# Graph layer with gathered rows: tiles of 121 edges in chunks of eight, in place of tiles of 128 in chunks of four

### What does this kernel compute?

```python
row, col = src, dst                    # 400,000 edges, dst sorted, 12,500 nodes of 128 features
h = relu(layernorm(x))
m_in = concat([h[row], edge_attr], 1)  # 128 + 64 features
messages = relu(m_in @ msg_w1 + msg_b1) @ msg_w2 + msg_b2
aggregated = segment_sum(messages, col, 12500)
u = relu(concat([h, aggregated], 1) @ upd_w1 + upd_b1)
out = x + u @ upd_w2 + upd_b2
```

### What was edited?

A tile holds 121 edges in place of 128, so 400,000 edges take 3,306 tiles and gathers in place of 3,125, in 137 blocks of 24 tiles and a last one of 18. Each gather moves 121 rows onto 121 partitions; they are spread over 11 DMA engines by the change's own description. A chunk is eight tiles in place of four with a window of 80 nodes in place of 64: three windows, three additions and products of 240 columns per block in place of six, six and 384. The three bases of a block are loaded into registers together. The attributes are laid out so that one block's are one contiguous run per partition; the last tiles are filled up with destinations of -1. Slots, order of the stages and the number of tiles in a block stay.

```diff
+EDGES = 121
-TILES = 4
-PAIR = 2 * TILES
+PAIR = 8
 PAIRS = 3
-WINDOW = 64
+WINDOW = 80
...
 def slot_rows(j):
-    return rows[:, j] if j < SLOTS // 2 else rows_late[:, j - SLOTS // 2]
+    return rows[0:EDGES, j] if j < SLOTS // 2 else rows_late[0:EDGES, j - SLOTS // 2]
...
 def gather(source, j, tiles):
     for t in range(tiles):
         pool.indirect_dma_start(slot_rows(j)[:, t, :], None, source,
-            bass.IndirectOffsetOnAxis(index[:, j, t:t + 1], 0))
+            bass.IndirectOffsetOnAxis(index[0:EDGES, j, t:t + 1], 0))
...
 return pe.matmul(columns(j, q, PAIR)[:, t * D:(t + 1) * D],
-                 attrs[half * K_ATTR:(half + 1) * K_ATTR, j % 2, q, e * P:(e + 1) * P],
+                 attrs[half * K_ATTR:(half + 1) * K_ATTR, j % 2, start:start + EDGES],
...
 for t in range(tiles):
-    c, e = q * 2 + t // TILES, t % TILES
-    last = pe.matmul(seg[:, j % 2, c * WINDOW:(c + 1) * WINDOW], slot_rows(j)[:, q * PAIR + t, :],
-                     mask[:, j % 2, c, e, :], start=(e == 0), stop=(e == TILES - 1 or t == tiles - 1))
+    last = pe.matmul(seg[:, j % 2, q * WINDOW:(q + 1) * WINDOW], slot_rows(j)[:, q * PAIR + t, :],
+                     mask[:, j % 2, q, t, :], start=(t == 0), stop=(t == tiles - 1))
...
 def update_sums(i, j):
-    width = chunks_of(b) * WINDOW
+    width = pairs_of(b) * WINDOW
...
 def accumulate(i, j):
-    for c in range(chunks_of(b)):
-        base = dve.value_load(base_row[0:1, bass.ds(b * BASES + c, 1)], min_val=0, max_val=N - 1)
+    registers = [dve.alloc_register(f"base{c}_of_{site}") for c in range(pairs_of(b))]
+    dve.load(registers, base_row[0:1, bass.ds(b * BASES, pairs_of(b))])
+    for c in range(pairs_of(b)):
+        base = bass.RuntimeValue.of_register_unchecked(registers[c], min_val=0, max_val=N - 1)
```

More of the change, by code:

```diff
@@ L1 @@
+import itertools
 import math
@@ L26 @@
 ROWS = 4
-BASES = 8
+BASES = 4
 EPS = 1e-5
@@ L41, in gnn_layer @@
     BLOCKS = src.shape[0]
-    K_ATTR = attr_last.shape[0]
+    K_ATTR = w_attr.shape[0]
     TILES_LAST = src_last.shape[1]
@@ L45, in gnn_layer @@
     LAST = BLOCKS
-    CHUNKS = -(-ALL_TILES // TILES)
+    PAIRS_LAST = -(-TILES_LAST // PAIR)
+    CHUNKS = BLOCKS * PAIRS + PAIRS_LAST
+    COLUMNS = PAIR // 2 * EDGES
     NP = N // (ROWS * UNROLL * 5)
@@ L57, in gnn_layer @@
     DP = dst_rows.shape[0]
[L58 removed]
+    DT = dst_rows.shape[1] // EDGES
     CUT = [(0, NP // 16 * 16), (NP // 16 * 16, NP)]
[L61 to L63 removed]
+    assert D == P and EARLY < SLOTS // 2 and TILES_LAST <= TILES_B and DP * DT >= ALL_TILES
+    assert GROUPS % UNROLL == 0 and GBODIES > 4 and NP <= P and NP * J == N and UNROLL <= DT
     table = nc.dram_tensor("table", (N, D), F32, kind="Internal").ap()
[L66 removed]
+    firsts = nc.dram_tensor("firsts", (1, DP * DT), F32, kind="Internal").ap()
     x_rows = x.rearrange("(g p r) d -> p g r d", p=NP, r=ROWS)
@@ L81, in gnn_layer @@
     REST = range(len(FINISH), GROUPS)
-    assert FINAL in FINISH.values() and len(REST) == 1
+    assert FINAL in FINISH.values() and len(REST) <= 2
     with ExitStack() as ctx:
@@ L149, in gnn_layer @@
                    x_all[0:NP, (J - ROWS) * D:J * D].rearrange("p (r d) -> p r d", r=ROWS)]
-        base_row = h_space[0:1, PAIR * P:PAIR * P + (BLOCKS + 1) * BASES].bitcast(I32)
-        h_t = attrs[:, :, :, :].rearrange("p s q e -> p (s q e)")[:, 0:UNROLL * ROWS * NP].rearrange("p (k e) -> p k e", k=UNROLL)
+        spot = 2 * ROWS * D
+        base_row = h_space[0:1, spot:spot + (BLOCKS + 1) * BASES].bitcast(I32)
+        spot += (BLOCKS + 1) * BASES
+        part = h_space[:, spot:spot + 2 * PAIRS * WINDOW].rearrange("p (s w) -> p s w", s=2)
+        part_wide = h_space[:, spot:spot + WIDE]
+        spot += 2 * PAIRS * WINDOW
+        mask_sum = h_space[0:EDGES, spot:spot + 2 * PAIRS * WINDOW].rearrange("p (s w) -> p s w", s=2)
+        assert PAIR * P <= 2 * ROWS * D and WIDE <= 2 * PAIRS * WINDOW
+        h_t = attrs[:, :, :].rearrange("p s e -> p (s e)")[:, 0:UNROLL * ROWS * NP].rearrange("p (k e) -> p k e", k=UNROLL)
         table_out = rows[0:NP, SLOTS // 2 - 1].rearrange("p t d -> p (t d)")[:, 0:UNROLL * ROWS * D]\
@@ L247, in gnn_layer, with last_one @@
                   (b_upd2_bc[:, :], b_upd2.to_broadcast([P, D]))]
+        def last_one(b):
+            return isinstance(b, int) and b == LAST
         def tiles_of(b, q):
-            return TILES_LAST if isinstance(b, int) and b == LAST else PAIR
-        def chunks_of(b):
-            return -(-TILES_LAST // TILES) if isinstance(b, int) and b == LAST else CHUNKS_B
+            return min(PAIR, TILES_LAST - q * PAIR) if last_one(b) else PAIR
         def pairs_of(b):
-            return 1 if isinstance(b, int) and b == LAST else PAIRS
+            return PAIRS_LAST if last_one(b) else PAIRS
         def pair_slot(j, q):
@@ L287, in exists @@
             b = block_of(i, j)
-            return not isinstance(b, int) or 0 <= b < LAST or (b == LAST and q == 0)
+            return not isinstance(b, int) or 0 <= b < LAST or (b == LAST and q < PAIRS_LAST)
         def rounds_of(i):
@@ L332, in _ @@
             store_table(0)
-            sp.dma_start(index[:, EARLY:SLOTS, :], src[EARLY:SLOTS].rearrange("b p t -> p b t")).then_inc(index_next_loaded, 16)
-            for p, q in ((0, DP // 16 * 16), (DP // 16 * 16, DP)):
-                sp.dma_start(dst_tiles[p:q], dst_rows[p:q]).then_inc(dst_loaded, 16)
+            sp.dma_start(index[0:EDGES, EARLY:SLOTS, :], src[EARLY:SLOTS].rearrange("b p t -> p b t")).then_inc(index_next_loaded, 16)
+            sp.dma_start(dst_tiles, dst_rows).then_inc(dst_loaded, 16)
             store_table(1)
@@ L458, in attr_loaded_for @@
             def attr_loaded_for(i, j):
-                last = exists(i, j) and isinstance(i, int) and block_of(i, j) == LAST
-                pe.wait_ge(attr_loaded[j % 2], (i * (SLOTS // 2) + j // 2) * 16 + (32 if last else 16))
+                pe.wait_ge(attr_loaded[j % 2], (i * (SLOTS // 2) + j // 2) * 16 + 16)
             def attr_product(i, j, q, t, stop):
-                half, e = t // TILES, t % TILES
+                half, e = t // (PAIR // 2), t % (PAIR // 2)
+                start = q * COLUMNS + e * EDGES
                 return pe.matmul(columns(j, q, PAIR)[:, t * D:(t + 1) * D],
-                                 attrs[half * K_ATTR:(half + 1) * K_ATTR, j % 2, q, e * P:(e + 1) * P],
+                                 attrs[half * K_ATTR:(half + 1) * K_ATTR, j % 2, start:start + EDGES],
                                  w_attr_sb[half * K_ATTR:(half + 1) * K_ATTR, :], start=True, stop=stop)
@@ L474, in attr_products @@
                 need(pe, summed, b * PAIRS + (q - 1))
-                order = sorted(range(tiles_of(b, q)), key=lambda t: (t % TILES, t))
-                for t in order:
+                for t in sorted(range(tiles_of(b, q)), key=lambda t: (t % (PAIR // 2), t)):
                     last = attr_product(i, j, q, t, True)
@@ L528, in update_sums @@
                 pe.matmul(spare[:, 0:width], w_both[:, :], part[:, j % 2, 0:width], start=True, stop=False)
-                pe.matmul(spare[:, 0:width], bias_both[:, :], mask_sum[:, j % 2, 0:width], start=False, stop=True)\
+                pe.matmul(spare[:, 0:width], bias_both[0:EDGES, :], mask_sum[:, j % 2, 0:width], start=False, stop=True)\
                     .then_inc(seg_ready, 1)
@@ L547, in wide_sums @@
                     for t in range(tiles):
-                        pe.matmul(spare[:, 0:WIDE], bias_both[:, :], mask_wide[:, t, :], start=(t == 0), stop=False)
+                        pe.matmul(spare[:, 0:WIDE], bias_both[0:EDGES, :], mask_wide[:, t, :], start=(t == 0), stop=False)
                     pe.wait_ge(wide_copied, s * WINDOWS + w + 1)
@@ L633, in edge_loops @@
                 update_sums(*behind(*one, 1))
-                hidden_sums(*one, 2)
-                hidden_sums(*two, 0)
+                for q in range(1, PAIRS_LAST):
+                    hidden_sums(*(one, two)[(q + 1) // PAIRS], (q + 1) % PAIRS)
+                    attr_products(*two, q)
+                for q in range(PAIRS_LAST, PAIRS_LAST + 2):
+                    hidden_sums(*(one, two)[(q + 1) // PAIRS], (q + 1) % PAIRS)
                 update_sums(*one)
@@ L643, in _ @@
             pe.wait_ge(rel_max_made, 1)
-            pe.matmul(spare[0:1, 0:P], rel_max[:, :], identity[:, :], start=True, stop=True).then_inc(rel_max_turned, 1)
+            pe.matmul(spare[0:1, 0:EDGES], rel_max[0:EDGES, :], identity[0:EDGES, 0:EDGES], start=True, stop=True).then_inc(rel_max_turned, 1)
             pe.wait_ge(update_made, after(GROUPS - 1))
@@ L810, in bound @@
             def bound(piece):
-                tiles = DT // UNROLL
-                dve.tensor_reduce(firsts_sb[:, piece * tiles:(piece + 1) * tiles],
-                                  dst_tiles[:, piece * tiles * P:(piece + 1) * tiles * P].rearrange("p (t e) -> p t e", t=tiles),
```

(101 more changed lines are left out.)

108 lines of the change are left out of this document (53 added, 55 removed).

### What does the profiler show before the change?

One profiled execution on the slowest core, in us unless ns is written; L12 is line 12 of the kernel. 1 busy time (PEld: TensorE's weight loads), 2 busy tenths in 40 slices (PEclk: granted clock), 3 DMA queues, 4 the chain that ended last, 5 costly groups with the idle time before them and its releaser, 6 DMA issues.

```text
span 5316.0 us, 42448 instructions
## 1 busy us (share of the span) xinstructions
PE 2684.1 (50%) x13796; PEld 2187.0 (41%) x13796; DVE 1421.6 (27%) x1983; ACT 537.2 (10%) x629; POOL 2952.7 (56%) x3133
## 2 busy tenths in 40 slices
PE   3347545454544545455454544545455454545557
PEld 2235444343443434344343443434344443434446
DVE  2313222222222222222222222222222222222226
ACT  2211000000000000000000000000000000001112
POOL 5544656556565555656556565655656565565550
PEclk6655656565565655556565565656556565555557
DMA  5311222222222222212222222222222222222221
GB/s 124 97 35 48 68 58 66 60 64 61 57 66 59 65 61 63 61 57 67 60 64 61 57 67 58 66 60 63 61 57 67 58 66 60 63 71 79 78 79 50
DMA packets 188107, 343.13 MB, mean 65 GB/s; under 512 B 73910, under 2 KB 74998, under 8 KB 187482
## 3 DMA queue, kind: packets, MB, share of 16 engines
q0 software_dynamic: 100000, 205.00, 14.4%
q1 hardware_dynamic: 79457, 121.83, 7.5%
q10 hardware_dynamic: 8406, 13.14, 0.8%
HBM read 326.93 MB, written 12.81 MB: 64 GB/s over the span
## 4 chain that ended last, share of the span: by engine, by line
PE 47%; issue 45%; another core or an unknown queue 4%; DVE 2%; ACT 1%; ACTq 0%; DVEq 0%; DMA 0%; SPq 0%
PE pre L465 21%; PE seg L512 18%; PE spare L528 4%; PE spare L529 2%; PE pre L487 1%; PE spare L562 1%; DVE space L988 0%; ACT rows L730 0%; ACT h_space L680 0%; DVE rows L949 0%; PE pre L496 0%; DMA space<-firsts 0%; DVEq L1022 0%; DVE x_all L949 0%
## 5 line engine op out<-in xcount | busy, mean ns | idle before, releaser
L465 PE MATMUL pre<-w_attr_sb,attrs 64*128 64x128 f32 x6250 | 1180.3, 378 | 2142.1 <-issue 2079.7
L388 POOL DMA_INDIRECT rows<-table,index x1517 | 1434.5, 946 | 1205.2 <-issue 568.3
L388 POOL DMA_INDIRECT x_all<-table,index x1536 | 1449.1, 943 | 1013.0 <-issue 660.3
L465 PEld LDWEIGHTS pre<-w_attr_sb,attrs 64*128 64x128 f32 x6250 | 886.4, 264 | 2397.8 <-issue 2320.9
L512 PE MATMUL seg<-space,rows 128*128 128x64 f32 x3178 | 544.9, 336 | 119.4 <-issue 116.3
L512 PEld LDWEIGHTS seg<-space,rows 128*128 128x128 f32 x3178 | 528.0, 253 | 172.3 <-issue 152.9
L949 DVE TENSOR_TENSOR x_all<-pre,x_all 128x1024 f32<-128x1024 f32 x192 | 229.4, 1220 | 1246.8 <-remote 1156.2
L512 PE MATMUL seg<-space,x_all 128*128 128x64 f32 x3072 | 507.2, 327 | 96.3 <-issue 93.1
L512 PEld LDWEIGHTS seg<-space,x_all 128*128 128x128 f32 x3072 | 487.8, 243 | 135.8 <-issue 117.1
L949 DVE TENSOR_TENSOR rows<-pre,rows 128x1024 f32<-128x1024 f32 (+1 forms) x190 | 226.3, 1218 | 1162.9 <-remote 1086.4
L718 ACT ACTIVATE rows<-rows 128x1024 f32<-128x1024 f32 x199 | 209.9, 1055 | 2278.3 <-DVE rows L949 1791.1
(11 more groups left out here) (78 smaller groups left out, 682.5 us busy)
## 6 DMA issues: line engine op xcount, KB each, us to landing
attrs<-in_attr SPq DMA_DIRECT2D x130, 768.0 KB
x_all<-table,index POOLq DMA_INDIRECT x1536
rows<-table,index POOLq DMA_INDIRECT x1517
table<-rows SPq DMA_DIRECT2D x25, 224.0 KB
h_space<-in_x ACTq DMA_DIRECT2D x13, 224.0 KB
out<-h_space ACTq DMA_DIRECT2D x13, 224.0 KB
x_all<-in_x ACTq DMA_DIRECT2D x12, 224.0 KB
out<-x_all ACTq DMA_DIRECT2D x12, 224.0 KB
```

Source lines behind the costliest of these rows:

```text
L388: pool.indirect_dma_start(slot_rows(j)[:, t, :], None, source, bass.IndirectOffsetOnAxis(index[:, j, t:t + 1], 0))\
L465: return pe.matmul(columns(j, q, PAIR)[:, t * D:(t + 1) * D], attrs[half * K_ATTR:(half + 1) * K_ATTR, j % 2, q, e * P:(e + 1) * P], w_att ...
```

### How long did it take before?

| | us |
|---|---|
| median of three runs | 5316.06 (5313.32 to 5318.82) |
| profiled execution | 5317.76 |
| its span in the profile | 5316.0 |
| TensorE matmul busy / weight loads busy | 2684.1 / 2187.0 |
| GpSimd busy, 3,133 instructions | 2952.7 |
| VectorE busy | 1421.6 |
| ScalarE busy | 537.2 |

### What did the forecast say?

It took GpSimd's gather phase, not DMA bandwidth, to set the period: 134.8 blocks of 33.8 us, 4556 us, with 362 us for start and end, less 10 us, give 4908, stated as 4930 us, between 4450 and 5490.

### What happened to the run time?

The kernel needs nearly the same time, 0.48% more.

The changed kernel took 5338.33 us (5334.06 to 5352.3), the kernel before, run beside it, 5314.51 us (5312.58 to 5318.82). The ratio is 1.0048, 95% interval 1.0037 to 1.0059: slower by half a per cent. The profiled execution has a span of 5337.6 us and a mean granted clock of 0.559.

A forecast was written before the change was run, and what follows sets the result against it.

The forecast's parts named there:

- the gather phase of GpSimd sets the period: Per block: 24 gathers, about 29.7 us, then a 9.3 us wait, repeating after 38.95 us; DMA bandwidth does not bound.
- the price of a gather: GpSimd's gather of 121 rows over 11 engines: 1.18 us by rows, 0.86 us by engines, 1.02 us taken.
- the predicted block of 33.8 us: Edge stage: 24.5 us of gathers plus 9.3 us of pause; 134.8 such blocks make 4556 us.
- the prediction's sum, 4908 us: Whole kernel: edge stage 4556 us, 362 us for start and end, less 10 us; written as 4930 us.
- the chunk of eight was taken for 10 us: TensorE: narrower block products take 120 us, wider windows add perhaps 80 us; half shows at most, 10 us subtracted.
- as the prediction hoped: Fewer engines per gather might end TensorE's issue stall, leaving only GpSimd's stream: about 4500 us.
- The other side that it named: Gathers still cost 1.25 us, the stall stays, 134.8 blocks of 38 us: 5480 us; chance of slower 0.35.
- the 362 us: Start and end of the kernel, left after 127.2 blocks of 38.95 us, 4954 us, in the kernel before.
- The break-even period of 36.8 us: GpSimd's block period at which the changed kernel would be neither faster nor slower: 36.8 us.

The follow-up runs named there:

- the kernel with 248 instructions: Changed kernel with tiles of 128 and six additions of 40 columns, the three bases of a block loaded together: 5302.3 us, ratio 0.9831 to the kernel before.

### Why was the prediction wrong?

**The outcome and its main cause.** The change is 0.48% slower because its two halves nearly cancel. Chunks of eight with tiles of 128 and all else as changed took 5033 us, 5.4% less than before; the tile of 121 on top of them costs 305 us, 6.1%, because a gather of 121 rows takes 1.33 us of GpSimd's time, where one of 128 rows takes 1.25 us, and there are 5.8% more of them.

**What the prediction had right.** It said that the gather phase of GpSimd sets the period of a block, and not the DMA bandwidth. With half of the gathers left out, and all other work kept, a block went from 37.0 to 19.1 us and the kernel from 5338 to 3091 us, while the DMA engines stayed at about a quarter busy.

**The step that failed: the price of a gather.** The prediction took 1.02 us from gather to gather for 121 rows on 11 engines, the middle between a price by rows (1.18) and one by engines (0.86). It measured 1.33 us, more than the 1.25 us of 128 rows; neither scaling holds. Busy per gather, the runs have 0.93 us at 112 rows, 0.95 at 128, 0.98 at 120 and 1.03 at 121. The Trainium skill ("DMA: Bandwidth & Descriptors", section "Why a DMA increments its semaphore by 16 and not by 1") says that a transfer is spread over the largest number of engines up to 16 that divides its outer size, by which these are 16, 16, 15 and 11 engines. The trace agrees: by the sizes of the packets on the gather queue the rows of one gather move as 16 packets of 3584 B, 16 of 4096 B, 15 of 4096 B, and for 121 rows 11 of 4096 B with 11 of 1536 B. The two sizes that go out in 16 equal shares are the cheap ones; with all small packets a gather is 48 packets at 121 rows (158,688 for 3,306) and 32 at the other three sizes.

**What that step cost.** Of the predicted block of 33.8 us, 24 gathers were put at 24.5 us and took 31.8, and the pause was put at 9.3 us and took 5.2. Over 134.8 blocks the first error is 984 us too little and the second 553 us too much; together they are the 430 us between the prediction's sum, 4908 us, and the 5338 us measured. (It wrote 4930 as 4908 rounded, which it isn't.) So the wrong pause hid more than half of the wrong price. Against chunks of eight with 128 rows, the tile costs 7.54 blocks more at 36.3 us, 274 us, and 24 x 0.08 us more in each of 134.8 blocks, 259 us. A pause shorter by 1.2 us per block gives 162 us back, and the 66 us left over lie outside of the stretch from which the blocks were taken.

**The second error: the chunk of eight was taken for 10 us and is worth 287.** The prediction priced it by TensorE's columns alone: narrower block products against wider windows. It did not look at VectorE. With tiles of 128 and chunks of eight, splitting the three additions per block into six with a load each, TensorE's matmuls unchanged, took the time from 5033 back to 5296 us, and six additions with one common load took 5302 us. So the gain goes with three additions in place of six, and not with the narrower products or the loads. In the kernels with six, the first sum of rows after the additions waits 20 to 25 us (mean), until the gathers are over; with three and the same tile it waits 12 us, and GpSimd's pause is 6.4 us in place of 8.6 to 8.9.

**What of that is not shown.** How the additions do it is open. They are done before the sum's wait begins, and the wait is for TensorE's signal, which comes later in the kernels with six. A second queue of instruction packets goes with the loss: between 1000 and 4000 us it has none with the loop of 158 VectorE instructions (as built, eight blocks, without those that only wait for a semaphore), 46 packets with 248, and 56 with 400 and with the kernel before's 424. Its count fell from 56 to 46 when VectorE's loop alone was made shorter, so it is put down to VectorE; no row names its engine. But its packets don't lie in the waits, and no run has six additions without them. TensorE's loop isn't quite the same either, since it counts six additions: 474 instructions as built in the kernels with six, 468 with three.

**The pause.** The prediction kept it at 9.3 us. It fell to 5.2 us, by two causes: the chunk of eight takes it from 8.9 to 6.4 us, and gathers of 120 or 121 rows take it further, to 4.1 and 5.2, whereas with 112 rows it is 7.4. So gathers on fewer engines go with a shorter pause, as the prediction hoped, but by less than their price: at 121 rows 24 x 0.08 = 1.9 us per block against 1.2 us.

**The other side that it named.** 5480 us was worked out from blocks of 38 us, which its own terms don't give: 24 gathers 1.25 us apart and the old pause are the 38.95 us of before, and 134.8 of those with the 362 us are about 5610 us. Both terms erred, since the gather is dearer and the pause shorter. The break-even period of 36.8 us held: 37.0 us was measured, and the kernel is half a per cent slower.

**What stays open.** Why TensorE issues only one or two matmuls in 4 us late in a gather phase isn't shown, nor why its signals come so late there. The slow stretch ends some 4 us after the gathers, the DMA engines are a fifth busy in it, and the clock is the same in the fast stretch of that phase. No run was made with another loop of TensorE's or with another kind of gathers.

### What carries over to other kernels?

Price an indirect DMA from a run of the very shape: fewer rows can cost more, and here sizes that 16 divides were the cheap ones, though 112 rows, the cheapest gather, made the slowest kernel (5803 us) by their number and a longer pause. Where a software gather stream sets the period, try small savings on the engines beside it too: three additions fewer per block on an engine that is 27% busy were worth 263 us, 5%, and the narrower matmuls of the same edit next to nothing. Split a change that does two things before judging it; here the better half alone was 5.4% faster and the whole 0.5% slower. Before a wait is put down to an engine's own instructions, find the semaphore that ended it.

### What was not expected of the hardware?

- A gather's GpSimd time was 0.93 us (112 rows), 0.95 (128), 0.98 (120) and 1.03 (121), so it does not go with the rows.
- VectorE's loop of 158 instructions as built went with no packets of the second instruction queue in 3000 us, one of 248 with 46, and the kernel was 3.7 points of the ratio slower. The Trainium skill ("Runtime: NRT & Kernel Launch", section "Instruction fetch mechanics") says that instructions are streamed in blocks and that the cost of crossing one is mostly hidden. The trace does not contradict it: none of the 77 long waits of the kernel with 248 instructions holds such a packet.
- TensorE's signal for a finished group of products comes late while gathers are in flight: the sum that waits for it starts 27 us after the last product's recorded end with six additions per block and 12 us after with three (means of the first sum of a block).
- After the last gather of a phase TensorE and VectorE start again together some 4 us later: in the changed kernel the last gather ends at 2570.3 us and both are back by 2574.6 us.
